# The last norm in parts of twelve and four row tiles, its last tiles shared by two engines, the output in four transfers

### Which function is being tuned?

```python
x = _layernorm(x + self_attention(x))            # x: 4 x 512 x 256, float32
x = _layernorm(x + cross_attention(x, ctx_1024))
x = _layernorm(x + ffn(x))   # ffn: x1 = x + mla(rmsnorm(x)); x1 + moe(rmsnorm(x1)), top 2 of 8 experts

def _layernorm(x, axis=-1, eps=1e-05):
    m = jnp.mean(x, axis=axis, keepdims=True)
    v = jnp.var(x, axis=axis, keepdims=True)
    return (x - m) / jnp.sqrt(v + eps)
```

### What was edited?

The two parts become twelve tiles and four (FIRST_OUT is 12). ScalarE normalises tiles 0 to 13, VectorE tiles 14 and 15 with one subtract-and-multiply each. The output is stored in four transfers of four tiles, each issued when its tiles are done; the last waits for both engines. A semaphore is added for this.

```diff
-ME_SEMS = ("dve_steps", ...
+ME_SEMS = ("last_out", "dve_steps", ...
...
-        TO = NT // 2
+        FIRST_OUT = NT - TB
...
-            for n in range(NT // TO):
-                sp.wait_ge(m["final"], UP + (n + 1) * TO)
-                sp.dma_start(out.rearrange("b (i p) d -> p (b i) d", p=P)[:, n * TO:(n + 1) * TO, :], X[:, n * TO:(n + 1) * TO, :]).then_inc(m["stored"], 16)
-            sp.wait_ge(m["stored"], 16 * (NT // TO))
+            for n in range(NB):
+                t0, t1 = n * TB, (n + 1) * TB
+                if n < NB - 1:
+                    sp.wait_ge(m["final"], UP + t1)
+                else:
+                    sp.wait_ge(m["final"], UP + t1 - TB // 2)
+                    sp.wait_ge(m["last_out"], UP + TB // 2)
+                sp.dma_start(out.rearrange("b (i p) d -> p (b i) d", p=P)[:, t0:t1, :], X[:, t0:t1, :]).then_inc(m["stored"], 16)
+            sp.wait_ge(m["stored"], 16 * NB)
...
-            for t in range(NT):
-                act.wait_ge(m["out_ready"], UP + t // TO + 1)
+            for t in range(NT - TB // 2):
+                act.wait_ge(m["out_ready"], UP + t // FIRST_OUT + 1)
                 nc.scalar.activation(X[:, t, :], X[:, t, :], ACT.Identity, bias=shift[:, t:t + 1], scale=rstd[:, t:t + 1]).then_inc(m["final"], 1)
...
-            for half in range(NT // TO):
-                t0 = half * TO
-                for n in range(t0 // TB, (t0 + TO) // TB):
+            for part, (t0, t1) in enumerate(((0, FIRST_OUT), (FIRST_OUT, NT))):
+                for n in range(t0 // TB, t1 // TB):
                     x = X[:, n * TB:(n + 1) * TB, :]
                     for j in range(2):
                         dve.wait_ge(y_loaded[2 * n + j], 16)
                         ch.step(nc.vector.tensor_tensor(x, x, y_in[j][:, n * TB:(n + 1) * TB, :], ALU.add))
-                r = rstd[:, t0:t0 + TO]
-                layer_norm_stats(nc, ch, xs[t0:t0 + TO], st, mv, r, tmp, 1e-5)
-                nc.vector.scalar_tensor_tensor(shift[:, t0:t0 + TO], mv[:, 0:TO, 0], -1.0, r, ALU.mult, ALU.mult).then_inc(m["out_ready"], 1)
-                dve.wait_ge(m["out_ready"], UP + half + 1)
+                r = rstd[:, t0:t1]
+                layer_norm_stats(nc, ch, xs[t0:t1], st, mv, r, tmp, 1e-5)
+                nc.vector.scalar_tensor_tensor(shift[:, t0:t1], mv[:, 0:t1 - t0, 0], -1.0, r, ALU.mult, ALU.mult).then_inc(m["out_ready"], 1)
+                dve.wait_ge(m["out_ready"], UP + part + 1)
+            for t in range(NT - TB // 2, NT):
+                n = t - FIRST_OUT
+                nc.vector.tensor_scalar(X[:, t, :], X[:, t, :], mv[:, n, 0:1], rstd[:, t:t + 1], ALU.subtract, ALU.mult).then_inc(m["last_out"], 1)
```

More of the change, by code:

```diff
@@ L1587 @@
 NX = 6
-ME_SEMS = ("dve_steps", "iota_ready", "masks_ready", "xn_ready", "tp_full", "tp_free", "lg_full", "diff_ready",
+ME_SEMS = ("last_out", "dve_steps", "iota_ready", "masks_ready", "xn_ready", "tp_full", "tp_free", "lg_full", "diff_ready",
            "ediff_ready", "scaled", "copied", "chosen", "ranked", "slots_ready", "tiles_ready", "x2_added", "x_turned", "t_ready", "h_full", "silu_ready",
```

### What did one profiled run look like?

How to read it: one execution, slowest core, us unless ns; L and a number is a source line. 1 busy time by engine, 2 the same in 40 slices (tenths; PEclk the granted TensorE clock), 3 DMA queues, 4 the chain that set the end, 5 groups by cost and what they waited for, 6 DMA issues and landing times. The chain is left out here.

```text
span 1833.1 us, 24681 instructions
## 1 busy us (share of the span) xinstructions
PE 1538.4 (84%) x8650; PEld 918.1 (50%) x8650; DVE 1143.9 (62%) x2128; ACT 834.6 (46%) x1447; POOL 262.4 (14%) x233
## 2 busy tenths in 40 slices
PE   3777874999999999999999998957999996249991
PEld 2444533454446454464454643345666665227670
DVE  4455465778775787757967578757888885301115
ACT  1454542454553445534455354414767762113332
POOL 3200000211121211212112111110000000432220
PEclk9889987999999999999999999977999997569995
DMA  3100002000000001000000000024000004322214
GB/s 118 46 1 1 1 1 61 1 13 13 30 13 6 13 13 34 14 6 7 13 13 13 6 13 7 17 94 88 1 2 1 1 1 158 118 76 65 64 59 148
DMA packets 63256, 61.75 MB, mean 34 GB/s; under 512 B 20544, under 2 KB 54336, under 8 KB 62880
## 3 DMA queue, kind: packets, MB, share of 16 engines
q1 hardware_dynamic: 59728, 50.83, 9.6%
q0 software_dynamic: 3408, 9.34, 1.4%
HBM read 41.21 MB, written 18.81 MB: 33 GB/s over the span
## 5 line engine op out<-in xcount | busy, mean ns | idle before, releaser
L1073 DVE TENSOR_SCALAR xa_ex<-xa_ex 128x1024 f32<-128x1024 f32 x256 | 183.2, 716 | 179.0 <-ACT xa_ex L960 177.6
L960 ACT ACTIVATE xa_ex<-xa_p_s 128x1024 f32<-128x1024 f32 x256 | 261.1, 1023 | 45.9 <-PE xa_p_s L818 45.7
L818 PE MATMUL xa_p_s<-xa_qT,xa_kT 64*128 64x512 f32 x1024 | 256.3, 617 | 10.2 <-ACT xa_kT L915 5.7
L829 PE MATMUL xa_p_o<-xa_ex,xa_kv 128*64 128x512 f32 x1024 | 250.7, 608 | 13.1 <-DVE xa_ex L1073 13.1
L1082 DVE TENSOR_TENSOR xa_acc<-xa_acc,xa_ex 128x1024 f32<-128x1024 f32 x192 | 256.2, 1334 | 6.6
L908 ACT ACTIVATE xa_kv<-xa_p_bg 128x512 f32<-128x512 f32 x128 | 77.1, 602 | 231.5 <-PE xa_p_bg L768 231.5
L757 POOL TENSOR_TENSOR xa_kv<-xa_t 128x256 f32<-128x256 f32 x64 | 67.3, 1051 | 724.3 <-DVE xa_t L989 724.3
L829 PEld LDWEIGHTS xa_p_o<-xa_ex,xa_kv 128*64 128x64 f32 x1024 | 61.4, 136 | 186.1 <-issue 149.0
L818 PEld LDWEIGHTS xa_p_s<-xa_qT,xa_kT 64*128 64x128 f32 x1024 | 87.2, 186 | 118.0 <-issue 61.1
L1460 ACT ACTIVATE la_prob<-la_p_s,la_nmx 128x512 f32<-128x512 f32 (+3 forms) x256 | 118.3, 536 | 34.9 <-DVE la_nmx L1557 33.8
L768 PE MATMUL xa_p_bg<-xw_wkv_hi,xa_cT_hi 128*128 128x256 f32 x512 | 113.4, 303 | 8.1 <-ACT xa_cT L902 4.5
(11 more groups left out here) (290 smaller groups left out, 2576.6 us busy)
## 6 DMA issues: line engine op xcount, KB each, us to landing
xa_rcp<-xa_inverse_rows SPq DMA_DIRECT2D x62, 128.0 KB, 2.9
rows<-la_blank SPq DMA_DIRECT2D x39, 129.0 KB, 5.5
me_xt<-rows SPq DMA_DIRECT2D x39, 129.0 KB, 2.1
xw_cx<-in_ctx SPq DMA_DIRECT2D x4, 1024.0 KB, 5.5
me_w1s<-in_L_ffn_w SPq DMA_DIRECT2D x8, 512.0 KB, 10.6
me_w2s<-in_L_ffn_w SPq DMA_DIRECT2D x8, 512.0 KB, 10.2
me_w1s<-routed SPq DMA_DIRECT2D x8, 512.0 KB, 7.5
xw_cx<-in_L_xattn_Wkv SPq DMA_DIRECT2D x4, 512.0 KB, 5.5
```

The costliest lines, as they stand in the source:

```text
L818: last = nc.tensor.matmul(p_s[:, u % 2, j, :], kT[rows, p % 2, c * P:(c + 1) * P], qT[rows, p % 2, :], start=True, stop=True)
L829: last = nc.tensor.matmul(p_o[j * XD:(j + 1) * XD, :], kv[:, p % 2, c, P + j * XD:P + (j + 1) * XD], ex[:, u % 4, j, :], start=(c == 0), s ...
L960: nc.scalar.activation(ex[:, u % 4, :, :], p_s[:, u % 2, :, :], ACT.Exp, scale=XD ** -0.5).then_inc(m["exp_ready"], 1)
L1073: nc.vector.tensor_scalar(e, e, LO, HI, ALU.max, ALU.min).then_inc(m["clipped"], 1)
```

### How long did it take before?

| | us |
|---|---|
| median of 3 runs | 1839.49 |
| lowest and highest run | 1831.9, 1842.84 |
| the profiled execution's own time | 1834.9 |
| its span in the trace | 1833.1 |
| busy in the span: TensorE matmul / VectorE / ScalarE | 1538.4 / 1143.9 / 834.6 |
| last scatter issued, from the span's start | 1793.47 |
| first add of the routed rows | 1800.15 |

### What was expected?

Only the last 40 us change, the second half setting the end: 2.4 us won by the last tiles and 1.5 by the smaller last store, given as 3.8 together, for 1835.7 us, range 1829.5 to 1841.5.

### Did it help?

About level: a run takes 0.22% less time than it did.

The changed kernel takes 1835.49 us (median of 22 runs, 1828.6 to 1840.38), the kernel before 1839.32 us (22 runs, 1831.9 to 1844.7) in the same comparison. The ratio is 0.9978, with a 95% interval of 0.9968 to 0.9987: about 4 us, clear of zero, and within half a per cent.

A forecast was written before the change was run, and what follows sets the result against it.

The forecast's parts named there:

- Adds five and six wait for their loads: Routed-row adds on VectorE: sixth load lands near 1807.7, its add ends at 1808.9, VectorE idles about 0.6 us.
- Part two is ready later, not earlier: VectorE, last four tiles: two adds, four statistics, four aggregates and the chain, ready at 1824.8, 0.55 us later than before.
- chain of small operations: VectorE after each part's aggregates: fifteen small operations of 0.2 us each, 3.2 us again in part two.
- Fewer tiles behind the statistics: Final scaling: ScalarE has two tiles left, VectorE two in parallel, done at 1825.9 instead of 1828.3, 2.4 us won.
- The last store is half as large: Last output store: 512 KB should land in 2.9 us, where 1024 KB took 4.4; another 1.5 us won.
- Four stores that queue, the named way to be slower: Output stores: four smaller ones queue, last landing 2 us later than before, at 1841.5 us; chance of slower 0.03.

### Why was the prediction right?

The forecast was 1835.7 us, no change clear of half a per cent, by way of 3.8 us saved in the last 40 us. Measured were 1835.49 us and a ratio of 0.9978 (0.9968 to 0.9987), which is 4.0 us of 1839.32, with an interval of 2.4 to 5.9 us. The main cause: the program ends when the last normalised tile has been stored, and the change puts less behind the last row statistics. In the trace, the stretch from the first add of the routed rows to the end fell from 32.95 to 29.08 us, 3.87 us. That the forecast time lies 0.2 us from the measured one is in part luck, as the timed difference is known to about 1.8 us either way; the steps below are the better test. Each step is taken as microseconds from that first add.

- **Adds five and six wait for their loads.** Forecast: the sixth load lands 7.6 us after the first add began, and VectorE idles 0.6 us more. Measured: the sixth add starts at 7.53 us, with two waits of 0.28 us. Loads land 1.5 us apart, and an add takes 1.23 us, so adds that come early idle between.
- **Part two is ready later, not earlier.** Forecast: 0.55 us later than before. Measured: 0.49 us (24.60 against 24.11 us). All sixteen statistics still run on VectorE, and the chain of small operations costs its 3.2 us twice, as before: from its first operation to ready it takes 3.28 us for twelve tiles and 3.17 for four. (The prediction counted fifteen operations of 0.2 us; the traces have sixteen, which is the 3.2 us that its sum used.) So the split gains nothing on VectorE; it gains on what comes behind.
- **Fewer tiles behind the statistics.** Forecast: the last tile done 2.4 us earlier. Measured: 2.46 us (25.69 against 28.15). With ScalarE doing the last four tiles alone, the end came at 30.03 us instead of 29.08: 0.95 us is the sharing's.
- **The last store is half as large.** Forecast: 1.5 us. Measured: 2.9 us to landing instead of 4.4, and 1.41 us less from the last tile's end to the end of the program (3.39 against 4.80 us). With the four stores put into the kernel before by themselves, the stretch was 31.46 us, 1.49 us shorter. With the new arithmetic and two stores of 1024 KB it was 30.60 us, 2.35 shorter. 1.49 and 2.35 make 3.84, the whole change 3.87: no part gives back what another wins. (The forecast's own 2.4 and 1.5 make 3.9, which it gave as 3.8.)
- **Four stores that queue, the named way to be slower.** It did not happen: the third store's burst ends before the fourth's begins, and all four land in 2.9 us.
- **Not a shift of the rest of the program.** With the new semaphore declared and nothing else changed, the kernel took 1.0001 of the time before (0.9986 to 1.0015), and the stretch was 33.01 us. The other way round, with one part of sixteen tiles and one store of 2048 KB, the stretch grew by 4.59 us to 37.54, and the time to 1.0031 (1.0016 to 1.0046).

The Trainium skill's page "VectorE: DVE Perf Modes" (section "The TRN2 errata — SBUF-src ops pay a fixed extra latency per instruction") gives (N + 151) / 0.96 ns for a float32 add of N elements, so an estimate of 1224 ns for 1024 and about 170 for 12. The trace agrees: 1224 to 1227 ns for the add, and 170 to 171 ns on average for a Newton step of the chain over twelve tiles. The Newton steps are not adds, so carrying the rule over to them is this document's doing and not the page's. The traces alone show how little the chain's length depends on the tiles in a part: 162 ns for a Newton step over four tiles, 166 over eight, 175 over sixteen.

The timed difference of the whole change, 4.0 us, agrees with the trace's 3.87, but the timings do not resolve its terms. With the stores alone the ratio was 0.9982 (0.9967 to 0.9998), with the arithmetic alone 0.9975 (0.9963 to 0.9987), and both intervals hold the whole change's 0.9978. At face value they would be worth 3.3 and 4.6 us, twice the whole change together. Part of this goes with TensorE's clock, which differs from run to run. Of the 35 runs of the kernel before that were timed beside them, the 18 with a mean granted clock of 0.924 or more took 1839.84 us (median), the 17 below it 1842.88 us. With the arithmetic alone 8 of 10 runs had the higher clock; with one part of sixteen tiles and one store 2 of 12 had it. One straight line of time against mean clock for all 79 runs on that chip gives a rough estimate at equal clock: 1.7 us won by the stores, 3.0 us by the arithmetic, 3.7 us lost by one part and one store, each with a standard error of about 0.7 us. That is nearer to the traces' 1.49, 2.35 and 4.59 us. For the 22 runs of before in the main comparison no clocks are on record. The sizes of the terms rest on the traces, one of each kernel.

### What carries over to other kernels?

At the end of a program, count what must still run after the last common result: tiles on one engine, then the size of the last transfer. Make the last part small, share its tiles with an engine that is idle by then, and store it by itself; here that was 0.95 us for two tiles shared and 1.5 us for 512 KB less in the last store. When such a gain is smaller than the spread of the runs, compare traces from an event inside the stage, not by their spans.

### What did the runs show of the hardware that was not expected?

**The clock falls behind the same gap in one run and not in the next.** The stage of the latent attention is the same program in every kernel here, yet its probability transposes span 281.3 us in two traces (the kernel before with four stores alone, and with one part and one store) and 276.6 to 276.9 in the five others. Both long ones have a stretch at a lower granted clock that the others lack. These are the matmuls of the transposes (count, shortest, median and longest in ns, first and last start), first in the changed kernel (1526.5 - 1249.8 = 276.7 us), then in the kernel before with four stores alone (281.3 us):

```profile
L1360 PE MATMUL la_p_f<-ident,la_prob x640: 272/273/474, 1249.8 to 1526.5; 128*128 128x128 f32 x160
...
L1360 PE MATMUL la_p_f<-ident,la_prob x640: 272/273/476, 1251.8 to 1533.1; 128*128 128x128 f32 x160
```

Here is one batch boundary in windows of 2 us, the busy time and count of TensorE's matmuls, its weight loads, VectorE, ScalarE and GpSimd, then PEclk (1.00 is 2.4 GHz, 0.50 is 1.2 GHz), DMA share and rate; first the changed kernel:

```profile
1326.00:1328.00 2.00, 1.52 (x12) 1.07 (x10) 2.00 (x7) 1.47 (x5) 0.00 (x0) 1.00 0.00 0
1328.00:1330.00 2.00, 0.75 (x5) 0.55 (x6) 1.93 (x5) 1.25 (x3) 0.00 (x0) 1.00 0.00 0
1330.00:1332.00 2.00, 2.00 (x26) 1.15 (x26) 1.89 (x4) 1.44 (x4) 0.00 (x0) 1.00 0.00 0
1332.00:1334.00 2.00, 2.00 (x24) 1.47 (x18) 1.60 (x3) 0.94 (x2) 0.00 (x0) 1.00 0.00 0
```

Then the kernel before with four stores alone, in which the boundary comes 2 us later:

```profile
1328.00:1330.00 2.00, 1.46 (x12) 1.01 (x10) 2.00 (x8) 1.54 (x5) 0.00 (x0) 1.00 0.00 0
1330.00:1332.00 2.00, 0.82 (x5) 0.61 (x6) 1.93 (x6) 1.20 (x3) 0.00 (x0) 0.93 0.00 0
1332.00:1334.00 2.00, 2.00 (x10) 1.35 (x9) 1.43 (x3) 1.04 (x3) 0.00 (x0) 0.50 0.00 0
1334.00:1336.00 2.00, 2.00 (x20) 0.59 (x16) 1.85 (x3) 0.38 (x2) 0.00 (x0) 0.50 0.00 0
1336.00:1338.00 2.00, 2.00 (x12) 1.57 (x8) 0.24 (x1) 0.55 (x1) 0.00 (x0) 0.50 0.00 0
1338.00:1340.00 2.00, 2.00 (x22) 1.18 (x20) 0.54 (x2) 1.75 (x4) 0.00 (x0) 0.86 0.05 12
...
1400.00:1420.00 20.00, 17.98 (x150) 11.86 (x149) 15.58 (x30) 12.69 (x27) 0.00 (x0) 0.91 0.00 1
```

TensorE was busy for 0.75 us of 2 in the one and 0.82 in the other; the first kept 2.4 GHz, the second ran at 1.2 GHz for about 6 us, with 10 to 20 matmuls in a window where the first had 24 to 26. A second, shallower fall (0.91 over 1400 to 1420 us) stands in the same two traces. The 4.4 to 4.7 us between the long and the short ones are more than the 3.87 us that the whole change is worth. The Trainium skill's page "TensorE: Matmul & The Clock Gate" (Part 1, "What's actually happening") calls the watch over the engine's activity free-running, not tied to the kernel's start; the same gap with two outcomes agrees with that, but nothing here varied its timing on purpose, so the cause of the fall is argued, not shown.

**The start varies too.** The first matmul of the cross attention's keys and values comes at 306.5 us in the trace before and at 310.5 to 314.2 in the six others. Why was not followed up.

**A store's fixed part.** 512, 1024 and 2048 KB landed in 2.9, 4.4 and 7.5 us, which is about 1.5 us for each 512 KB (some 340 GB/s) and about 1.4 us that does not shrink with the size. By this estimate a last store of 256 KB would win about 0.75 us more and each halving after it less; none was tried. The Trainium skill's page "DMA: Bandwidth & Descriptors" (section "Anatomy of one DMA — SWDGE (gpsimd) path") fits 2.0 us and 436 GB/s for transfers of another queue, which by estimate would be 3.2, 4.4 and 6.8 us. SyncE's queue here shows a smaller fixed part and a lower rate, and the measurement decides. The page's section "Specifications" gives about 358 GB/s as a core's share of HBM. The 335 to 355 GB/s of the stores lie just below it, but nothing here shows that this share is what holds them: the loads of the routed rows in the same trace ran at 369 to 384 GB/s for about 1.9 us.
